# Last six layer norms of a decoder layer: inverse deviation as exp(-0.5 ln(v + eps)) on ScalarE instead of a power on GpSimd, with another order on VectorE

## The edit

For norms 23a, 23b, 32a, 32b, 33a and 33b, VectorE no longer adds epsilon and GpSimd no longer takes the power. ScalarE computes ln(variance + eps) and then exp(-0.5 of it), as a step `root` in its list; a GpSimd memset fills the epsilon column once. VectorE's list near the end is reordered: scaling 23a comes directly after the statistics of 23b, the fp8 rounding of half 3a comes ahead of the residual sum 32b, and the statistics of 32b come after the rounding of half 3b. Who scales which norm is unchanged.

```diff
+        eps = sb("eps", [128, 1])
...
+        eps_out, log_out, root_out = sem("eps_out"), sem("log_out"), sem("root_out")
...
-        POWS = "10 11 12 13 20 21 30 22a 22b 31 23a 23b 32a 32b 33a 33b".split()
+        POWS = "10 11 12 13 20 21 30 22a 22b 31".split()
+        ROOTS = "23a 23b 32a 32b 33a 33b".split()
...
+        def wait_rstd(eng, l, b, h=""):
+
+            if f"{l}{b}{h}" in ROOTS:
+                eng.wait_ge(root_out, ROOTS.index(f"{l}{b}{h}") + 1)
+            else:
+                eng.wait_ge(pow_out, POWS.index(f"{l}{b}{h}") + 1)
...
+            def root(l, b, h):
+
+                n, t = ROOTS.index(f"{l}{b}{h}") + 1, slice(TILES[h][0], TILES[h][-1] + 1)
+                act.wait_ge(mv_out, norm_at(l, b, h) + 1)
+                act.wait_ge(eps_out, 1)
+                nc.scalar.activation(var_e[:, b, t], mv[:, b, t, 1], ACT.Ln, bias=eps[:, 0:1]).then_inc(log_out, 1)
+                act.wait_ge(log_out, n)
+                nc.scalar.activation(rstd[:, b, t], var_e[:, b, t], ACT.Exp, scale=-0.5).then_inc(root_out, 1)
...
-            f(2, "a"); f(2, "b"); cast(3, "a"); divide(3, "a"); cast(3, "b"); divide(3, "b"); x(3, "a"); f(3, "a")
-            x(3, "b"); f(3, "b")
+            f(2, "a"); root(2, 3, "a"); f(2, "b"); root(2, 3, "b"); cast(3, "a"); divide(3, "a"); root(3, 2, "a")
+            cast(3, "b"); divide(3, "b"); x(3, "a"); f(3, "a"); root(3, 2, "b"); x(3, "b"); f(3, "b")
+            root(3, 3, "a"); root(3, 3, "b")
...
             def scale(l, b, h=""):
 
-                pool.wait_ge(pow_out, POWS.index(f"{l}{b}{h}") + 1)
+                wait_rstd(pool, l, b, h)
...
                 P.memset(top[:, :, :, :], 0.0).then_inc(top_out, 1)
+                P.memset(eps[:, :], EPS).then_inc(eps_out, 1)
...
-            power(2, 2, "a"); power(2, 2, "b"); scale(2, 2, "b"); power(3, 1); scale(3, 1); power(2, 3, "a")
-            power(2, 3, "b"); scale(2, 3, "b"); power(3, 2, "a"); scale(3, 2, "a"); power(3, 2, "b")
-            scale(3, 2, "b"); power(3, 3, "a"); power(3, 3, "b")
+            power(2, 2, "a"); power(2, 2, "b"); scale(2, 2, "b"); power(3, 1); scale(3, 1)
+            scale(2, 3, "b"); scale(3, 2, "a"); scale(3, 2, "b")
...
                 last.then_inc(mv_out, 1)
+                if f"{l}{b}{h}" in ROOTS:
+                    return
                 dve.wait_ge(mv_out, n + 1)
                 V.tensor_scalar(var_e[:, b, t], mv[:, b, t, 1], EPS, None, ALU.add).then_inc(var_out, 1)
...
-                dve.wait_ge(pow_out, POWS.index(f"{l}{b}{h}") + 1)
+                wait_rstd(dve, l, b, h)
...
-            stats(2, 3, "a"); stats(2, 3, "b"); add(3, 2, "a"); scale(2, 3, "a"); stats(3, 2, "a"); add(3, 2, "b")
-            power_of_two(3, "a"); fp8(3, "a"); power_of_two(3, "b"); stats(3, 2, "b"); fp8(3, "b"); add(3, 3, "a")
+            stats(2, 3, "a"); stats(2, 3, "b"); scale(2, 3, "a"); add(3, 2, "a"); stats(3, 2, "a")
+            power_of_two(3, "a"); fp8(3, "a"); add(3, 2, "b"); power_of_two(3, "b"); fp8(3, "b"); stats(3, 2, "b"); add(3, 3, "a")
             stats(3, 3, "a"); add(3, 3, "b"); stats(3, 3, "b"); scale(3, 3, "a"); scale(3, 3, "b")
```

## The program it belongs to

```python
def _layernorm(x, axis=-1, eps=1e-05):
    m = jnp.mean(x, axis=axis, keepdims=True)
    v = jnp.var(x, axis=axis, keepdims=True)
    return (x - m) / jnp.sqrt(v + eps)

def _L0_ffn_ref(x, kernel, input_scale, kernel_scale, bias):
    x = x.astype(jnp.bfloat16)
    x_q = (x.astype(jnp.float32) / input_scale[0]).astype(jnp.float8_e4m3fn)
    k_q = (kernel.astype(jnp.float32) / kernel_scale[0]).astype(jnp.float8_e4m3fn)
    y = jnp.dot(x_q.astype(jnp.float32), k_q.astype(jnp.float32)) * (input_scale[0] * kernel_scale[0])
    return y.astype(jnp.bfloat16) + bias

x = _layernorm(x + _L0_attn_ref(x, ...))
x = _layernorm(x + _L0_xattn_ref(x, ctx_1024, ctx_1024, ...))
x = _layernorm(x + _L0_ffn_ref(x, ...))
```

## The kernel as it stood

| What | Value |
|---|---|
| Median of 3 runs | 396.3 us (395.38 to 396.64) |
| The profiled execution's own time | 395.42 us |
| Span of its trace | 393.4 us |
| Busy, PE / DVE / ACT / POOL | 93% / 74% / 61% / 71% |
| Chain that ended last, shares of the span | PE 81%, DVE 10%, ACT 3%, issue 3% |
| Power on GpSimd (L1039), 16 of them | 14.4 us busy, mean 898 ns |
| ScalarE activation of 128x512 (L345), mean | 598 ns |

### Profiler output for the unedited kernel

How to read it: one execution, slowest core, us unless ns; L and a number is a source line. 1 busy time by engine, 2 the same in 40 slices (tenths; PEclk the granted TensorE clock), 3 DMA queues, 4 the chain that set the end, 5 groups by cost and what they waited for, 6 DMA issues and landing times.

```text
span 393.4 us, 11411 instructions
## 1 busy us (share of the span) xinstructions
PE 367.2 (93%) x4360; PEld 267.8 (68%) x4360; DVE 291.7 (74%) x944; ACT 240.7 (61%) x384; POOL 277.9 (71%) x369
## 2 busy tenths in 40 slices
PE   8889999999999999999999999999999999997821
PEld 5767777778777777777777777767877764553310
DVE  4778877777878777887798988875336547698896
ACT  2476677666776667766667666755031555779841
POOL 4499978987788978887888878789456404214674
PEclk9999999999999999999999999999999999999985
DMA  7111121221111122112221111111000000000001
GB/s 256 40 16 29 30 45 22 32 42 29 22 20 19 16 34 44 31 27 31 42 42 17 16 17 24 22 14 18 13 2 15 0 2 2 2 1 2 29 27 54
DMA packets 48294, 11.25 MB, mean 29 GB/s; under 512 B 39536, under 2 KB 47344, under 8 KB 48240
## 3 DMA queue, kind: packets, MB, share of 16 engines
q1 hardware_dynamic: 48096, 10.39, 14.3%
q10 hardware_dynamic: 144, 0.13, 0.1%
HBM read 5.12 MB, written 1.05 MB: 16 GB/s over the span
## 4 chain that ended last, share of the span: by engine, by line
PE 81%; DVE 10%; ACT 3%; issue 3%; DMA 1%; SPq 0%; POOL 0%; POOLq 0%; DVEq 0%; ACTq 0%
PE banks L201 17%; PE banks L168 16%; PE banks L250 10%; PE banks L840 8%; PE banks L222 5%; PE banks L174 5%; PE banks L150 5%; PE banks L884 3%; PE banks L897 2%; PE banks L186 2%; DVE unused L419 2%; PE banks L863 2%; PE banks L820 2%; PE banks L188 2%; DVE top L1142 1%
## 5 line engine op out<-in xcount | busy, mean ns | idle before, releaser
L419 DVE CUSTOM_DVE_ANT_0 unused<-banks,neg_mask 128x512 bf16<-128x512 f32 (+3 forms) x256 | 112.6, 486 | 36.9 <-PE banks L150 36.3
L338 ACT ACTIVATE probs<-banks 128x768 f32<-128x768 f32 (+1 forms) x96 | 84.9, 885 | 58.8 <-PE banks L174 58.7
L201 PE MATMUL banks<-probs,v_nat 128*32 128x512 f32 (+3 forms) x1024 | 74.7, 433 | 0.0
L580 POOL TENSOR_TENSOR attn_t<-attn_t,r_neg 128x512 f32<-128x512 f32 x32 | 41.6, 1300 | 30.4 <-DMA r_neg<-r_neg 30.4
L559 POOL TENSOR_SCALAR_AFFINE_SELECT probs<-probs 128x256 f32<-128x256 f32 x128 | 51.2, 412 | 15.9 <-ACT probs L338 15.5
L201 PEld LDWEIGHTS banks<-probs,v_nat 128*32 128x32 f32 x1024 | 34.4, 110 | 38.1 <-issue 32.1
L1039 POOL TENSOR_TENSOR rstd<-var_e,halves 128x4 f32<-128x4 f32 (+1 forms) x16 | 14.4, 898 | 56.4 <-DVE var_e L1116 56.1
L168 PE MATMUL banks<-q_hi,k_hi 64*128 64x256 f32 (+3 forms) x256 | 43.5, 333 | 1.6 <-ACT probs L338 1.6
L174 PE MATMUL banks<-shift,ones_r 64*128 64x256 f32 (+3 forms) x256 | 42.0, 320 | 1.1 <-DMA shift<-neg_max 1.1
L345 ACT ACTIVATE attn_t<-banks 128x512 f32<-128x512 f32 x32 | 19.1, 598 | 38.6 <-PE banks L201 38.6
L168 PE MATMUL banks<-q_hi,k_lo 64*128 64x256 f32 (+3 forms) x256 | 41.7, 318 | 0.0
(11 more groups left out here) (138 smaller groups left out, 857.9 us busy)
## 6 DMA issues: line engine op xcount, KB each, us to landing
shift<-neg_max SPq DMA_DIRECT2D x256, 0.5 KB, 2.0
r_neg<-r_neg SPq DMA_DIRECT2D x64, 64.0 KB, 2.0
attn_t<-w_qkv SPq DMA_DIRECT2D x1, 1152.0 KB, 6.8
x_s<-x_nat SPq DMA_DIRECT2D x8, 128.0 KB, 2.6
attn_t<-xT SPq DMA_DIRECT2D x3, 256.0 KB, 7.0
wo_s<-wo SPq DMA_DIRECT2D x4, 128.0 KB, 2.6
out<-y_out SPq DMA_DIRECT2D x2, 256.0 KB, 2.0
out<-y_out SPq DMA_DIRECT2D x4, 128.0 KB, 1.7
```

The costliest lines, as they stand in the source:

```text
L201: last = mm(o_ps[QUARTER[2 * part + h], j * T:S], v_nat[:, v // 2 % 2, j, v % 2, h * D + part * Q:h * D + (part + 1) * Q], p_of(v, j, h, 0 ...
L338: nc.scalar.activation(probs[:, v % 2, AT[j]:AT[j] + 2 * n].rearrange("p (h s) -> p h s", h=2), st[:, :, 0:n], ACT.Exp, scale=D ** -0.5).t ...
L419: last = V.tensor_tensor_reduce(out=unused[:, h, at:at + n], in0=max_banks(v, k)[:, h, at:at + n], in1=neg_mask[:, S - n:S], scale=-1.0, s ...
L580: nc.gpsimd.tensor_tensor(attn, attn, r_neg[:, v % 2, :], ALU.mult).then_inc(product_out, 1)
```

## Forecast, written ahead of the run

VectorE was taken to bound the last 20 us: the last half about 1.3 us earlier, less 0.72 at the copy (about 0.6 kept), plus 0.4 at the end, gives 1.0 us; predicted 395.3 us, range 394.4 to 396.2.

## Measured

The edit hardly moved the run time (-0.39%).

The kernel takes 394.4 us (median of 15 runs, 393.26 to 395.56) against 396.01 us before (15 runs, 395.03 to 396.71). The ratio is 0.9961, 95% interval 0.9949 to 0.9973, so 1.1 to 2.0 us less. The profiled execution took 393.74 us, its span is 391.9 us.

A forecast was written before the change was run, and what follows sets the result against it.

The forecast's parts named there:

- Epsilon additions leave VectorE's list ahead of the last rounding: VectorE before the last fp8 rounding: four epsilon additions, about 0.19 us each with the step behind, 0.75 us together, come off.
- Statistics of 32b move behind the rounding: VectorE near the last fp8 rounding: 0.76 us of statistics leaves the path, against 0.2 us for new gaps between dependent steps.
- The copy behind the root gives part back: ScalarE after the last rounded half: its copy waits behind 32b's root, coming 1.26 us after the half, not 0.54; 0.72 lost.
- The very end: Last aggregation to last scaling, 1.04 us before: root needs about 0.5, hidden behind 0.6 us scaling 33a; about 0.4 won.
- The price of a root: ScalarE's logarithm and exponential over two columns: 0.5 us estimated for a pair with hand-overs, against 0.85 over 256 columns.
- No table load between logarithm and exponential: ScalarE's roots: pair estimate rested on an earlier pair over 256 columns, 0.85 us with no table load between.
- The strongest rival: End of kernel: casts sharing ScalarE with roots stop earlier rounding, copy 1.1 us later, end wins nothing; 397.4 us; slower 0.07.
- within 0.3%: Whole kernel time: the case of a change within 0.3%, chance 0.50, beside 0.43 for faster by more and 0.07 for slower.

## Looking back

### Why the prediction was right about the end of the kernel, and what it left out

The main cause of the faster time: with ScalarE taking the logarithm and the exponential, VectorE loses the epsilon additions that stood ahead of the last fp8 rounding, and the way from the last variance to the last scaling is 0.44 us shorter. Between the aggregation of norm 23a and the last scalings the kernel takes 12.07 us instead of 13.10, 1.03 us less; the prediction's sum was 1.0. With the roots alone, on VectorE's old order, it took 11.78 us; with the new order alone 13.42. So the roots bring 1.32 us and the new order costs 0.3. In these points a norm is named by layer part, batch and half: 32b is the norm of part 3 on the second half of batch 2. "The last half" is the second half of batch 3, the last that is rounded to fp8.

- **Epsilon additions leave VectorE's list ahead of the last rounding: right, a little more than said.** The prediction put four additions at 0.75 us, because VectorE ran nearly without a gap there. With the roots and the old order the last half landed 0.87 us earlier. In the chain of waits of the kernel before (start us, us, engine tile line) the four stand on the path itself:

```profile
377.74 0.17 DVE var_e L1116
...
378.61 0.17 DVE var_e L1116
...
380.66 0.32 DVE var_e L1116
...
384.37 0.06 DVE var_e L1116
```

With the four gaps of 0.02 us ahead of them that is 0.80 of the 0.87 us. No piece of GpSimd is in the chain between the aggregation of 23a and the last rounding, so by this chain it was not the faster deviation that brought the rounding forward. No run took the additions out and left the powers.

- **Statistics of 32b move behind the rounding: this term was mis-sized.** The prediction took 0.76 us off and put 0.2 on for new gaps, 0.56 net. The runs with and without the new order land only 0.30 us apart (7.66 and 7.36 us after the aggregation of 23a). The chains show part of it: the statistics had filled the wait between the power-of-two step and the first rounding step that reads it (0.12 us open in the new order), the statistics of 32a took 0.50 instead of 0.40 us right behind the sum that they read, and the sum of 32b took 0.56 instead of 0.42; what slowed that last one was not tested. The two steps in the chain of the kernel after, then with the roots and the old order:

```profile
379.28 0.50 DVE stats L1129 x2
...
382.12 0.56 DVE r_s L1112
```

```profile
379.59 0.40 DVE stats L1129 x2
...
380.50 0.42 DVE r_s L1112
```

The same error came again with the new order and the old powers, where 0.8 us was expected and 0.27 measured.

- **The copy behind the root gives part back: right in kind and nearly in size.** 0.72 us was forecast, 0.61 measured (1.15 us from landing to copy instead of 0.54). With the copy ahead of the root in ScalarE's list it was 0.55 again, and the end came 0.56 us earlier than with the whole change. The copy stood in ScalarE's list behind a step that waits for statistics which the copy doesn't need.
- **The very end: right.** About 0.4 us was forecast by hiding the root behind the scaling of 33a. Start of the last aggregation to the last scaling fell from 1.29 to 0.85 us. The root is only just hidden: the chain still runs through it. With roots for the last two norms alone that piece fell to 0.84 us and nothing else moved.
- **The price of a root: nearly right.** 0.5 us was estimated for a pair with its hand-overs; the pair is 0.29 and 0.20 us, and 0.60 with them, from the end of an aggregation to the scaling that waits for the root. The Trainium skill, "ScalarE: Activation LUTs", section "What ACT_TABLE_LOAD costs", gives an activation 280 ns plus 0.833 ns a column when its bias is a column in memory, and 186 ns plus the same with immediate values. An estimate from that page's figures for two columns is 0.28 and 0.19 us; the trace, with 0.29 and 0.20, agrees.
- **No table load between logarithm and exponential: right.** The trace after has one load in all, as before, 1,283 ns at the start of the kernel (the groups of instructions, ScalarE, of the kernel after):

```profile
L324 ACT ACT_TABLE_LOAD x1 | 1.3, 1283 | 1.2 <-PEq L1291 1.2
```

The same page of the Trainium skill, section "Table sets: the hidden batching unit", says that one set holds both functions, so that a logarithm followed by an exponential needs one load; the trace, with its one load, agrees with that too.

- **The strongest rival did not come true.** It had the casts on ScalarE hold the rounding back. The rounding came earlier in all three kernels with six roots. In the kernel after, the first cast of the last batch started 1.50 us after the aggregation of 23a, where it had been 2.53 before.
- **That the sum came out at 1.0 is in part luck.** Between the two kernels the last half lands 1.17 us earlier, where 1.31 was forecast: the additions brought 0.12 more than said and the moved statistics 0.26 less. The copy gave back 0.11 less than said.
- **The step that failed in the total: the sum was taken for the whole.** The median fell by 1.6 us (interval 1.1 to 2.0), by 0.39% (0.27 to 0.51) and not by the 0.25% that 1.0 us would be; the chance of 0.50 went to "within 0.3%". The 394.4 us lie at the lower end of the stated range, 394.4 to 396.2. A part of that is the base: the forecast counted from 396.3 us, the median of three runs, and fifteen runs gave 396.01. In the two profiles the rest is 0.31 us that the kernel after is ahead already at the aggregation of 23a, in work that the change doesn't touch, and 0.16 us behind the start of the last scalings. There is one profile each of six kernels, and ScalarE's last copy in self-attention shows the same lead: it started between 281.47 and 281.57 us in the three with six roots, and between 281.88 and 282.14 in the three others (before, the new order alone, roots for the last two norms alone). The medians go the same way: with six roots they fell by 0.6 to 0.7 us more than the way from the aggregation of 23a to the last scalings did, just beyond their intervals, with two roots by 0.3 more, inside its interval. So the lead went with the change here, but its cause was not found, and with one profile for each kernel chance is not excluded.

### What to carry to other kernels

At the serial end of a kernel, count what stands in front of the last dependent step in each engine's list, not the busy sums: a small step moved to another engine gains only if its new place doesn't hold up something that was ready, as the copy behind the root did here (0.56 us). Independent work that is moved behind a chain of dependent steps can gain less than its duration, where it had been filling that chain's waits: 0.76 us of work, 0.30 us of gain here. And when two changes come in one edit, try each alone: here one brought 1.3 us and the other cost 0.3, until the copy was moved as well: then the new order gained 0.27.

### What the runs showed of the hardware that was not expected

TensorE's granted clock falls from 2.4 to 1.2 GHz near the end, and not at the same place in every execution. In the profiles of before and after it is 1.00 to 380 us, with TensorE idle between 378 and 380. In the four other kernels (parts of the change alone, or with one step moved) it falls between 374 and 376 us (0.57 to 0.74 in that stretch). In the 2 us ahead of that, 372 to 374, TensorE was busy 0.75 to 1.09 us in all six. The stretches of the kernel after and of the kernel with the six roots and VectorE's old order (start and end of the stretch, its length, each engine's busy time and count, granted clock as a share of 2.4 GHz, DMA share, GB/s):

```profile
374.00:376.00 2.00, 1.23 (x10) 1.04 (x10) 1.86 (x7) 0.81 (x2) 1.53 (x2) 1.00 0.03 8
```

```profile
374.00:376.00 2.00, 1.56 (x8) 1.56 (x9) 1.86 (x7) 0.71 (x2) 1.38 (x2) 0.57 0.00 0
```

The eight cross-attention output products in it, in the timeline of the kernel after and then of the kernel with the six roots and the old order, there with the residual sum that waits for them:

```profile
374.71 1.11 PE L832 MATMUL banks<-w_x_s,on_t 128*128 128x128 f32 x8
```

```profile
374.63 2.02 PE L832 MATMUL banks<-w_x_s,on_t 128*128 128x128 f32 x8
...
376.69 0.42 DVE L1118 TENSOR_TENSOR r_s<-banks,xn 128x256 f32<-128x256 f32 x1 [0.43 <-PE banks L832]
```

This is the residual sum of 23b, which VectorE's list has ahead of the statistics of 23a. It waits 0.31 to 0.43 us for TensorE in the four kernels in whose profile the clock has fallen and not at all in the two others, and the way from the last rounding step of batch 2 to the aggregation of 23a is 0.40 to 0.56 us longer. So a difference of half a microsecond in a single profile of this kernel can be the place where the clock fell, which is why all six kernels are compared from the aggregation of 23a on. Whether it moves the whole time was not shown. Of the 15 timed runs of the kernel after, nine have a mean granted clock of 0.984 to 0.986 and a mean span of 392.5 us, six have 0.977 to 0.979 and 393.05. Split in the same way, between 0.981 and 0.982, the 23 runs of the kernel before differ by 0.4 us (393.6 and 394.0), but with roots for the last two norms alone the runs of the lower clock are not longer (393.1 against 393.3).
